# Leaving out the products that multiply the identity by itself in the later layers of a four-layer kernel

## The diff under test

All eight `keep_warm` calls of the later layers go, and the helper with them: 3, 2, 6, 1, 2, 3, 5 and 14 products. The two `keep_busy` calls of the first layer stay, and no other instruction changes.

```diff
     def tensor(pe):
-        def keep_warm(number, products):
-            keep_busy(nc, bank(number), ident, products)
-
...
             context_products()
-            keep_warm(HT_BANK, 3)
             scales_along_rows()
...
             scores(0, 1)
-            keep_warm(TURN_BANKS[0], 2)
             probabilities_transposed(0, 0)
-            keep_warm(TURN_BANKS[0], 6)
             query_biases(1)
             whole_transposed(1)
-            keep_warm(TURN_BANKS[0], 1)
             queries(1)
...
             output_transposed(0)
-            keep_warm(TURN_BANKS[0], 2)
             projected(0)
-            keep_warm(TURN_BANKS[0], 3)
             output_transposed(1)
             projected(1)
             own_products_summed()
-            keep_warm(TURN_BANKS[0], 5)
             for t in range(TT):
                 adapted_rows_transposed(t)
             for t in range(TT):
                 adapter_dots(t)
-            keep_warm(SCORE_BANKS[0][0], 14)
             chosen_transposed()
             adapter_back()
```

## The computation

```python
x = x + L0_xattn(layernorm(x), ctx)   # 16 heads twice: self and context, fp8-rounded inputs
x = x + L0_ffn(layernorm(x))          # top 2 of 8 experts, and a shared one
x = x + L1_xattn(layernorm(x), ctx)   # 16 heads of 16, int8-rounded inputs and weights
x = x + L1_ffn(layernorm(x))          # picks one of 8 adapters for each row

# L1_xattn
q = qdq(x) @ qdq(wq).T + bq
k, v = split(ctx @ wkv.T + bkv)
attn = softmax(q @ k.T / sqrt(16))
out = qdq(attn @ v) @ qdq(wp).T + bp
# L1_ffn
gate = sigmoid(slope * (sum((select_weight . normed(x - mean_diff)) ** 2) - center))
s, e = gate.max(), gate.argmax()
out = (1 - s) * x + s * (bias[e] + degen[e] @ (update[e] . (x - debias[e])))
```

## Baseline

| | |
|---|---|
| time, median of 3 runs | 186.67 us (186.61 to 186.70) |
| profiled execution: its time, its span | 186.71 us, 185.0 us |
| spans of the 8 cores | 184.1 to 185.0 us |
| mean granted TensorE clock, by core | 0.991 to 0.994 |
| TensorE busy | 165.4 us, 89% of the span |
| VectorE, ScalarE, GpSimd busy | 139.7, 113.5, 52.4 us |
| identity products, line 58 | 164 records, 23.0 us |

### One profiled run, no edit

The page is one execution under the profiler, slowest core; times in us unless marked ns, Lnnn a source line. Parts: engine busy times, 40 slices in busy tenths (PEclk is TensorE's granted clock), DMA queues, the critical chain, the costliest instruction groups (busy, mean ns, idle before and its releaser), DMA issues.

```text
span 185.0 us, 3555 instructions; the slowest of 8 cores (184.1 to 185.0 us)
## 1 busy us (share of the span) xinstructions
PE 165.4 (89%) x1108; PEld 144.3 (78%) x1108; DVE 139.7 (76%) x524; ACT 113.5 (61%) x350; POOL 52.4 (28%) x87
## 2 busy tenths in 40 slices
PE   4999966897999999998998989798999999888870
PEld 4999644666999999997997978697999987586660
DVE  2647784786697997999999979586897948578461
ACT  3076418177789998779997999653554654442310
POOL 5900720527383444160707100001040202000500
PEclk9999999999999999999999999999999999999997
DMA  4799999989799911930000000000000000000001
GB/s 99 217 324 314 329 270 181 156 213 300 268 331 289 187 29 60 303 153 0 0 2 4 0 0 2 4 0 0 2 4 0 0 4 2 0 0 0 4 2 57
DMA packets 6343, 18.99 MB, mean 103 GB/s; under 512 B 1772, under 2 KB 3380, under 8 KB 5812
## 3 DMA queue, kind: packets, MB, share of 16 engines
q0 software_dynamic: 2016, 10.75, 22.6%
q1 hardware_dynamic: 4308, 8.01, 14.8%
HBM read 20.59 MB, written 0.26 MB: 113 GB/s over the span
## 4 chain that ended last, share of the span: by engine, by line
PE 55%; DVE 21%; ACT 14%; issue 6%; POOL 2%; DVEq 0%; ACTq 0%; POOLq 0%
PE ps L58 9%; PE ps L1738 7%; PE ps L702 7%; PE ps L1753 4%; ACT a_p L359 4%; PE ps L797 3%; PE ps L824 3%; ACT a_px L361 3%; PE ps L783 2%; PE ps L1789 2%; DVE a_top L603 2%; DVE work L595 2%; PE ps L811 2%; DVE a_q_stats L499 2%; PE ps L834 1%
## 5 line engine op out<-in xcount | busy, mean ns | idle before, releaser
L58 PE MATMUL ps<-ident 128*128 128x128 f32 x164 | 23.0, 301 | 2.6 <-POOL ident L251 2.6
L58 PEld LDWEIGHTS ps<-ident 128*128 128x128 f32 x164 | 22.2, 217 | 3.1 <-POOL ident L251 2.6
L226 POOL TENSOR_TENSOR a_q_rstd<-a_q_var,minus_half 128x8 f32<-128x8 f32 x8 | 13.4, 1681 | 32.5 <-DVE a_q_var L503 32.5
L359 ACT ACTIVATE a_p<-ps,a_top 128x256 f32<-128x256 f32 x32 | 15.2, 474 | 10.6 <-DVE a_top L604 10.5
L797 PE MATMUL ps<-work 128*128 128x256 f32 x64 | 20.0, 394 | 0.0
L824 PE MATMUL ps<-a_pT,work 128*128 128x256 f32 x64 | 17.5, 396 | 1.7 <-ACT a_pxT L370 1.7
L1130 POOL TENSOR_TENSOR late_rstd<-late_mv,minus_half 128x1 f32<-128x1 f32 x6 | 3.5, 586 | 53.1 <-DVE late_mv L1391 53.1
L1738 PE MATMUL ps<-w_q,xs_parts 128*128 128x256 f32 x100 | 17.0, 295 | 0.3 <-issue 0.3
L702 PE MATMUL ps<-w_q,xs_parts 128*128 128x256 f32 x128 | 17.2, 287 | 0.0
L702 PEld LDWEIGHTS ps<-w_q,xs_parts 128*128 128x128 f32 x128 | 15.9, 191 | 0.1
L603 DVE TENSOR_REDUCE a_top<-ps 128x1 f32<-128x256 f32 x32 | 13.4, 419 | 3.1 <-PE ps L798 2.3
(11 more groups left out here) (238 smaller groups left out, 410.9 us busy)
## 6 DMA issues: line engine op xcount, KB each, us to landing
w_q<-in_w_q POOLq DMA_DIRECT2D x8, 512.0 KB, 10.4
late_up<-in_up SPq DMA_DIRECT2D x1, 2304.0 KB, 12.3
w_q<-in_up POOLq DMA_DIRECT2D x1, 2304.0 KB, 12.1
a_w_kv<-in_w_kv POOLq DMA_DIRECT2D x4, 512.0 KB, 15.1
a_w_kvx<-in_w_kvx SPq DMA_DIRECT2D x4, 512.0 KB, 13.9
a_w_out<-in_w_out POOLq DMA_DIRECT2D x1, 2048.0 KB, 30.9
late_down<-in_down SPq DMA_DIRECT2D x1, 1152.0 KB, 15.8
late_w_kv<-in_a_wkv SPq DMA_DIRECT2D x1, 512.0 KB, 13.7
```

Source lines behind the costliest of these rows:

```text
L58: nc.tensor.matmul(bank[:, 0:128], ident[:], ident[:], start=True, stop=True)
L226: nc.gpsimd.tensor_tensor(out, var, minus_half[0:rows, 0:columns], ALU.pow).then_inc(ready, 1)
L359: nc.scalar.activation(p[:, s, t], ps_s[:, t, 0:S], ACT.Exp, bias=top[:, s, t, 0:1], accum_out=total[:, s, t, 0:1])
```

## Measured

New time over old: 1.0207, so slower.

The changed kernel takes 190.47 us (190.33 to 190.55, 4 executions) against 186.64 us: 1.0207 times the time before, with a 95% interval of 1.0191 to 1.0223. It is 3.8 us slower, within the forecast range.

A forecast was written before the change was run, and what follows sets the result against it. It took a chain of dependent steps as the bound, with TensorE's clock lost in two stretches: 2.7 + 2.5 - 0.15 = about 5 us, taken as 4.5 because some cores fall late; 191.2 us, range 188.4 to 194.0.

The forecast's parts named there:

- Removed work frees almost nothing: Whole changed stretch: removed products are almost all issued while the next real input is still being made; 0.15 us freed.
- The clock is lost in both stretches: Scores' stretch and tail: with eight cores and the slowest counted, TensorE's clock falls in each, costing 2.7 and 2.5 us.
- one to two us of idleness is enough: Idle gaps of TensorE: this much makes the clock fall, read from cores 2 and 3 after their last products.
- 2.0 plus 0.4 to 1.0 us: First stretch: four score records of 1.98 us double (+2.0), and the small query products add 0.4 to 1.0.
- near 163: First stretch: the time in us at which the lost clock was expected to return.
- some 4 us: Steady work needed for the clock to recover, from 16 identical products at the start that took 3.78 us.
- everything doubles: Products at the low clock take twice as long: 236 ns each at the start against 118 ns late.
- 2.5 us was forecast: Second stretch: adapter dots about 1.1, transposition 0.4, closing products 0.7 and row transposition 0.3 us added.
- the row that the forecast doubled: Closing products at the kernel's end: a row of 0.71 us, expected to add 0.7 us.
- I allow 0.15 us: Gain from removing the first three products, which push the scale products against the first transposition.
- the forecast 4.5 us: Whole kernel: net loss taken, from a sum of about 5 us less where a core falls late.

## Review

### Why the prediction was right, and where it was wrong

The cause, outright: the removed products had kept TensorE's granted clock at 1.00 (2.4 GHz) through stretches of small dependent steps. Without them it falls to 0.50 (1.2 GHz), and the products behind the fall take 1.5 to 1.9 times as long. On the core that is slowest after the change, the score products took 3.78 us in place of 1.98, the adapter dots 2.02 in place of 1.37 and the closing products 2.08 in place of 1.13. With the tail's products alone left out the kernel took 188.80 us; with them put back and the others still out, 188.43; with all out 190.47, against 186.64.

- **Removed work frees almost nothing: right.** The forecast said that nearly all products end before the next real input is ready and gave them 0.15 us. Where the clock stayed at 1.00, the stretch from the last query biases to the last weighted value took 9.77 us with and without them. From the end of the context products to the first expert product it became 3.15 us from 3.21: a gain of 0.06, where the first three products had stood.
- **The clock is lost in both stretches: right for the tail, half right for the scores.** The tail lost it on all eight cores, the scores on five of eight in the traced execution. On the other three the same gap of 1.8 us passed at 1.00. The forecast counted on the slowest core, and that held. Its rule, "one to two us of idleness is enough", was read from the time after the last product of two cores. But on these cores TensorE had had only two short steps since the last 28 identity records ended, 3.5 and 4.7 us before the fall.
- **Sizes: the sums fit, some terms did not.** For the scores 2.0 plus 0.4 to 1.0 us was forecast. The core slowest after the change lost 2.42: 0.21 up to the start of the scores, 1.80 in them, 0.41 behind them. It was forecast to have the clock back near 163 and had it at 164.3; the three cores that had it back by 161.4 lost only 1.4. The forecast's recovery of "some 4 us" came from the first 16 identity records of the kernel, which took 3.78 us, but these are the start of a longer series: its 36 records took 7.23 us. At 118 ns each they would have taken 4.2. At 236 ns for a slow one, an estimate from these figures is that some 26 were slow, for about 6 us. That "everything doubles" was too much for the short steps: the scores took 1.9 times as long, the dots only 1.5 times. For the tail 2.5 us was forecast, and 2.27 to 2.52 came. That it fits is in part luck, as the errors of its terms cancel: the dots were over-sized (1.1 forecast, 0.65 measured) and the closing products under-sized (0.7 against 0.95), since the row that the forecast doubled held two of their four records; the transposition ahead of them gave 0.25 for 0.4, the row transpositions 0.20 for 0.3, and the projection and the summed products, which were left out of the sum, 0.2.
- **The step that failed: "I allow 0.15 us" for the first three products, as a gain alone.** They guard the clock of the expert units, the packed products of the second layer. With them alone left out, the kernel took 187.90 us in the median of ten executions: six near 188.0, in which one to three cores took 30.1 us for the experts in place of 28.8, and four near 186.4. The forecast looked for idle gaps and put nothing down for the packed expert stretch, whose entry is sparse. In the traced execution of the whole change one core lost 1.3 us there.
- **Where the rest of the forecast 4.5 us went: into the spread between cores.** The sum was added to the time of the slowest core before. But the core that was slowest after the change had started its experts at 127.27 us, 0.77 earlier than the slowest one before (128.04). It then lost 2.42 and 2.28, 4.70 together, and ended its last product 3.94 later; its span is 3.8 longer (188.8 against 185.0 us). In the traced execution the four cores that came latest out of the first layer lost 1.3 or 1.4 us ahead of the tail, two earlier ones 2.4, and the two earliest nothing. Measured apart, leaving out the tail's products alone costs 2.16 us and leaving out all others alone 1.78. That makes 3.94, against 3.83 together.

The other explanation, that a TensorE which has to wait starts its next step later at any clock, does not hold. With the last 14 products alone left out, the step behind the uncovered wait started 3.65 us after the dots, as before; it was its own length that changed, 0.69 us for 0.44. What decides on which core the clock falls was not varied and is argued only from the order of the cores.

### What to carry to other kernels

A product that nothing reads can be worth more than its time, and it costs little or nothing where it fits into a wait (the first three removed products had cost 0.06 us on the path): find the waits of TensorE, and price each by what stands behind it at half the clock up to the next return. Look for such prices also at packed stretches that follow sparse work, not only at small steps. Count the slowest core over several executions: with the first three products left out, six of ten executions had a core that lost its clock and four had none.

### What the runs showed of the hardware that was not expected

- **The same idle stretch makes the clock fall on one core and not on another, in an order that the kernel's first products already show.** After the change, the cores whose first 18 products (36 records) took 5.71 and 5.96 us kept the clock through the scores; those with 6.09 and 6.54 lost 2.4 us, those with 6.69 to 6.78 lost 1.4, and the one with 6.96 lost it among the experts instead. With the tail's products put back the order is the same: 5.72 to 5.94 us kept the clock, 6.40 to 6.62 lost 2.4 us, and 7.09 lost it among the experts. With the first three products alone left out, the three cores that lost had 7.03 to 7.11 us, the five others 6.85 or less. The Trainium skill, "TensorE: Matmul & The Clock Gate", section "What's actually happening", says that "the default state is throttled, and activity releases the throttle", and that the hardware's watch over activity is not restarted by a kernel. By that rule each core meets the same instructions at another point of the watch, and the order of the cores agrees with it.
- **The time from the end of dense work to the fall varies by 2 us.** Before the change the clock fell 3.5 us after the last 28 identity records on core 3 and 4.7 us after them on core 2, with two short steps between. With the last 14 products left out it fell 2.7 us after the dots on core 0 and 4.2 on core 1.
- **The clock can fall when work has resumed.** With the last 14 products alone put back, it fell on core 6 at about 173.1, during the adapter dots, after an idle gap of 1.58 us that had ended at 171.1. It came back at about 176.5.
- **The granted clock of the profile does not show the low level at the start.** It reads 1.00 from the first microsecond on every core, while the first 36 identity records took 5.71 to 7.23 us before and after the change, 159 to 201 ns each. Of the same kind, the next 56 records on core 2 before took 6.42 us, 115 ns each. The durations are the surer sign.
